# Two-layer transformer on one core: V emptied in slot 0, the swap ahead of the loads, the residual sum in slot 4, one normalisation over two banks, and another order of sums in layer two

### What is the reference?

```python
def layer0(x, t):                                    # 32 x 256 x 256
    nx = ada_rmsnorm(x, t, ...)                      # rms norm, scale and shift from the condition
    q, k, v = nx @ wq + bq, nx @ wk + bk, nx @ wv + bv
    q, k = rope(q), rope(k)
    probs = softmax(einsum('bshd,bthd->bhst', q, k) / sqrt(16))
    x = x + (probs @ v) @ wo + bo
    nx = ada_rmsnorm(x, t, ...)
    return x + (gelu(nx @ w_gate) * (nx @ w_up)) @ w_down     # 1024 hidden channels

def layer1(x, w):
    h = gamma(w) * layernorm(x) + beta(w)
    q, k, v = h @ Wqkv.T + bqkv
    h1 = (softmax(q @ k.T) / sqrt(256) @ v) @ Wp.T + bp + x
    return gamma(w) * layernorm(h1) + beta(w) + h1
```

### What was edited?

Seven things are moved or merged; the matmuls and their number stay.

- In a long step, ScalarE empties V (`take_v`) in slot 0 and no longer in slot 1 behind the copy of the rotated q and k.
- SyncE issues the half-swap of q and k of job i ahead of the loads of the input and of the residual. The store of the normalised rows moves to the next step.
- VectorE makes the residual sum (`add_res`) in slot 4, ahead of the maxima of slot 5; the statistics of the input move to slot 3, the shift of the closing norm (`shiftN`) to slot 6, and ScalarE's `scaleN` to slot 7.
- `norm_o` divides by the softmax sums with one reciprocal and one multiplication over two adjacent banks.
- In the short steps the banks 0, 1 and 2 become 1, 2 and 0 for the same names in the same order.
- In the short steps `attn_low` stands ahead of `qk1_lower` of the second half.
- In layer two, VectorE subtracts the mean and multiplies by the gain (`gainB`), ScalarE multiplies by the inverse deviation in slot 7 (`scale_row`), and GpSimd makes one sum instead of a product and a sum.

```diff
-SHORT_BANKS = {"mB": 2, "q0": 1, "o0": 2, "o1": 0, "q1": 1, "mA": 0, "oT": 2, "V": 0, "TA": 2, "out": 0}
+SHORT_BANKS = {"mB": 0, "q0": 2, "o0": 0, "o1": 1, "q1": 2, "mA": 1, "oT": 0, "V": 1, "TA": 0, "out": 1}
...
+            def gainB(j):
+
+                wait(dve, n.gs_loaded, j - B, 16, 16)
...
                 for tt in range(TT):
+                    V.scalar_tensor_tensor(out=x_ffn[:, tt, :], in0=mid_of(j)[:, tt, :], scalar=mv[1][:, tt, 0:1],
+                                           in1=gs[:, 0, :], op0=ALU.subtract, op1=ALU.mult).then_inc(n.scaledB, 1)
...
-                for tt in range(TT):
-                    o = bank(j, f"o{tt}")[:, :].rearrange("p (h c) -> p h c", c=32)
-                    wait(dve, n.o_turned, j, 2, tt + 1)
-                    V.reciprocal(rc[:, tt, :], o[:, :, HD]).then_inc(n.rc_made, 1)
...
+                first = bank_number(j, "o0")
+                o = d_banks[:, first:first + TT, :].rearrange("p t (h c) -> p (t h) c", c=32)
+                wait(dve, n.o_turned, j, 2, 2)
+                V.reciprocal(rc[:, :], o[:, :, HD]).then_inc(n.rc_made, 1)
+                wait(dve, n.rc_made, j, 1, 1)
+                V.scalar_tensor_tensor(out=attn[:, :, :].rearrange("p t (h c) -> p (t h) c", c=HD), in0=o[:, :, 0:HD],
...
                     if sl == 3:
                         if on(i - 2):
                             attn_low(i - 2)
-                        if on(i - 3, 0):
-                            gate_up(i - 3, 0)
                         if on(i - 4, 0):
                             moments(i - 4, 2, n.msN, False)
-                    if sl == 4:
-                        if on(i + 1, 1):
-                            qk1_lower(i + 1, 0)
                         if on(i + 2, 0):
                             sumsA(i + 2)
                             moments(i + 2, 0, n.msA, True)
                         if on(i - 3, 0):
+                            gate_up(i - 3, 0)
+                    if sl == 4:
+                        if on(i + 1, 1):
+                            qk1_lower(i + 1, 0)
+                        if on(i - 3, 0):
                             hid_lower(i - 3, 0)
                         if on(i + 1, 0):
                             times_cos(i + 1, 0)
-                        if on(i - 4, 0):
-                            shiftN(i - 4)
-                    if sl == 5:
                         if on(i - 2):
                             add_res(i - 2)
+                    if sl == 5:
+                        if on(i - 2, 0):
+                            sumsB(i - 2)
                         if on(i + 1, 0):
                             qk_lower(i + 1, 0)
                         if on(i - 3, 0):
                             gate_up(i - 3, 1)
-                        if on(i - 2, 0):
-                            sumsB(i - 2)
...
                     if sl == 5:
+                        if on(i - 2):
+                            attn_low(i - 2)
                         if on(i + 1):
                             qk1_lower(i + 1, 1)
-                        if on(i - 2):
-                            attn_low(i - 2)
                     if sl == 6 and on(i - 3):
-                        scaleB(i - 3)
+                        gainB(i - 3)
...
+            def scale_row(j):
+
+                wait(act, n.scaledB, j, 2, 2)
+                wait(act, n.rstdB, j, 1, 1)
+                for tt in range(TT):
+                    A(x_ffn[:, tt, :], x_ffn[:, tt, :], ACT.Copy, scale=rstd[1][:, tt:tt + 1]).then_inc(n.scaled_row, 1)
...
+                        if on(i):
+                            take_v(i)
                         if i == B - 1:
                             act.wait_ge(n.qk_made, 4 * B)
                             high_w1(0)
                     if sl == 1:
                         if on(i, 0):
                             qk_higher(i, 1)
-                        if on(i):
-                            take_v(i)
...
-                wait(pool, n.scaledB, j, 2, 2)
-                G.tensor_tensor(x_ffn[:, :, :], x_ffn[:, :, :], gs[:, 0:1, :].broadcast_to([P, TT, D]),
-                                ALU.mult).then_inc(n.scaled_row, 1)
-                wait(pool, n.scaled_row, j - B, 1, 1)
+                wait(pool, n.scaled_row, j - B, 2, 2)
...
             def long_step(i):
+                if on(i, 0) and i > 0:
+                    swap(i, 1)
                 if on(i + 2):
                     load_x(i + 2)
                 if on(i - 2):
                     load_res(i - 2)
-                if on(i, 0) and i > 0:
-                    swap(i, 1)
```

More of the change, by code:

```diff
@@ L169, in build_program @@
         zero = sb("zero", [P, TT])
-        rc = sb("rc", [P, TT, H])
+        rc = sb("rc", [P, TT * H])
         gs, x_out = qk_sw[:, 0], qk_sw[:, 1]
@@ L176, in build_program @@
         o_bank = ctx.enter_context(nc.psum_tensor("o_bank", [P, 512], F32))
-        d_bank = [ctx.enter_context(nc.psum_tensor(f"d_bank{k}", [P, 512], F32)) for k in range(3)]
+        d_banks = ctx.enter_context(nc.psum_tensor("d_banks", [P, 3, 512], F32))
+        d_bank = [d_banks[:, k, :] for k in range(3)]
         first_in = sem("first_in")
@@ L334, in o_turn @@
                 for tt in range(TT):
-                    o = take_bank(j, f"o{tt}", n.o_normed, 2 * j + tt + 1)
+                    o = take_bank(j, f"o{tt}", n.o_normed, j + 1)
                     for g in range(4):
@@ L346, in turn_attn @@
             def turn_attn(j):
-                wait(pe, n.o_normed, j, TT, TT)
+                wait(pe, n.o_normed, j, 1, 1)
                 turn_rows(take_bank(j, "oT", n.a_low, j + 1), attn, n.a_turned)
@@ L697, in scaleB @@
                 wait(dve, n.rstdB, j, 1, 1)
-                if on(j, 0):
-                    wait(dve, n.a_turned, j, 1, 1)
-                elif j == B:
+                wait(dve, n.a_turned, j, 1, 1)
+                for tt in range(TT):
+                    V.tensor_scalar(xn[:, tt, :], mid_of(j)[:, tt, :], rstd[1][:, tt:tt + 1], None,
+                                    ALU.mult).then_inc(n.scaledB, 1)
+            def gainB(j):
+                wait(dve, n.gs_loaded, j - B, 16, 16)
+                if j == B:
                     wait(dve, n.stored, B - 1, 16, 16)
@@ L734, in norm_o @@
                 wait(dve, n.a_turned, j - 1, 1, 1)
-                for tt in range(TT):
-                    o = bank(j, f"o{tt}")[:, :].rearrange("p (h c) -> p h c", c=32)
-                    wait(dve, n.o_turned, j, 2, tt + 1)
-                    V.reciprocal(rc[:, tt, :], o[:, :, HD]).then_inc(n.rc_made, 1)
[L739 to L743, removed]
+                first = bank_number(j, "o0")
[4 more added lines that the diff above has]
+                V.scalar_tensor_tensor(out=attn[:, :, :].rearrange("p t (h c) -> p (t h) c", c=HD), in0=o[:, :, 0:HD],
+                                       scalar=1.0 if on(j, 0) else D ** -0.5,
+                                       in1=rc[:, :].unsqueeze(2).broadcast_to([P, TT * H, HD]),
+                                       op0=ALU.mult, op1=ALU.mult).then_inc(n.o_normed, 1)
             def attn_low(j):
@@ L877, in long_step @@
                             gate_up(i - 3, 2)
+                        if on(i - 4, 0):
+                            shiftN(i - 4)
                     if sl == 7:
@@ L1147, in long_step @@
                             qk_higher(i + 1, 0)
-                        if on(i - 4, 0):
-                            scaleN(i - 4)
                         if on(i - 3, 0):
@@ L1156, in long_step @@
                     if sl == 7:
+                        if on(i - 4, 0):
+                            scaleN(i - 4)
                         if on(i - 2, 0):
@@ L1175, in short_step @@
                         norm_highA(i + 2)
+                    if sl == 7 and on(i - 3):
+                        scale_row(i - 3)
                     if on(i - 1):
@@ L1257, in rootB @@
                 wait(pool, n.scaledB, j - 1, 2, 2)
+                if on(j - 1, 1):
+                    wait(pool, n.scaled_row, j - 1 - B, 2, 2)
                 G.tensor_tensor(rstd[1][:, :], ms[1][:, :], mhalf[:, :], ALU.pow).then_inc(n.rstdB, 1)
@@ L1414, in long_step @@
                     load_res(i - 2)
-                if on(i, 0) and i > 0:
-                    swap(i, 1)
+                if on(i - 5, 0):
+                    store_norm(i - 5)
                 if on(i - 1):
@@ L1430, in long_step @@
                     build_stack(i + 1, 0)
-                if on(i - 4, 0):
-                    store_norm(i - 4)
             def short_step(i):
@@ L1438, in short_step @@
                     max_rows(i - 1, 1)
+                if i == SHORT:
+                    store_norm(i - 5)
                 if on(i - 4):
@@ L1450, in short_step @@
                     max_rows(i, 0)
-                if i == SHORT:
+                if on(i - 4, 0):
                     store_norm(i - 4)
```

### Where does the old version spend its time?

How to read it: one execution, slowest core, us unless ns; L and a number is a source line. 1 busy time by engine, 2 the same in 40 slices (tenths; PEclk the granted TensorE clock), 3 DMA queues, 4 the chain that set the end, 5 groups by cost and what they waited for, 6 DMA issues and landing times.

```text
span 2105.9 us, 45183 instructions
## 1 busy us (share of the span) xinstructions
PE 1850.1 (88%) x17232; PEld 1502.7 (71%) x17232; DVE 1506.2 (72%) x2613; ACT 1279.1 (61%) x2026; POOL 521.4 (25%) x425
## 2 busy tenths in 40 slices
PE   4568999989999999999998989998989898988986
PEld 4347878778777777877777877887666666666663
DVE  4546777777777777777677776676777777777774
ACT  2235666667567566666666756666666666666663
POOL 2322221222222222222122221001222222222224
PEclk9868999999999999999999999999999999999997
DMA  5344434444344344444443534444767676666762
GB/s 166 72 71 77 82 76 87 73 76 91 74 80 81 77 83 81 81 81 75 89 79 69 95 66 78 72 81 83 140 115 135 111 136 117 124 129 111 138 111 66
DMA packets 177158, 196.32 MB, mean 93 GB/s; under 512 B 21489, under 2 KB 146961, under 8 KB 176306
## 3 DMA queue, kind: packets, MB, share of 16 engines
q1 hardware_dynamic: 176946, 193.44, 48.9%
HBM read 49.60 MB, written 25.23 MB: 36 GB/s over the span
## 4 chain that ended last, share of the span: by engine, by line
PE 49%; issue 12%; DVE 11%; SPq 8%; ACT 8%; DMA 7%; POOL 5%; DVEq 0%; POOLq 0%; ACTq 0%
PE d_bank L258 10%; PE d_bank L260 8%; PE d_bank L259 8%; PE o_bank L328 7%; PE s_pair L303 7%; PE d_bank L264 6%; DMA qk_sw<-qk 6%; SPq L1369 5%; DVE mx L647 4%; PE t_pair L317 3%; POOL qk L1278 2%; ACT ath L1045 2%; DVE nmr L688 2%; DVE qk_hl L780 2%; ACT probs L1008 1%
## 5 line engine op out<-in xcount | busy, mean ns | idle before, releaser
L647 DVE TENSOR_REDUCE mx<-s_pair 128x4 f32<-128x1024 f32 x512 | 626.5, 1224 | 320.2 <-PE s_pair L303 319.9
L1008 ACT ACTIVATE probs<-t_pair 128x1024 f32<-128x1024 f32 x512 | 525.4, 1026 | 405.4 <-PE t_pair L317 403.5
L258 PE MATMUL d_bank<-nbh,wh 128*128 128x256 f32 x1024 | 306.7, 299 | 52.4 <-DVE x_mids L761 52.4
L303 PE MATMUL s_pair<-stack 48*128 48x256 f32 x2048 | 270.4, 344 | 51.7 <-DVE mx L647 30.1
L259 PE MATMUL d_bank<-nbh,wl 128*128 128x256 f32 x1024 | 293.4, 287 | 0.0
L260 PE MATMUL d_bank<-nbl,wh 128*128 128x256 f32 x1024 | 292.9, 286 | 0.0
L328 PE MATMUL o_bank<-probs,val 128*17 128x256 f32 x4096 | 288.7, 402 | 0.0
L303 PEld LDWEIGHTS s_pair<-stack 48*128 48x128 f32 x2048 | 161.3, 195 | 162.2 <-DVE mx L647 74.5
L258 PEld LDWEIGHTS d_bank<-nbh,wh 128*128 128x128 f32 x1024 | 197.5, 193 | 90.6 <-issue 86.1
L317 PE MATMUL t_pair<-stack 49*128 49x256 f32 x2048 | 214.4, 288 | 2.9 <-ACT probs L1008 2.7
L1274 POOL TENSOR_TENSOR qk_sw<-qk_sw,rope 128x512 f32<-128x512 f32 x64 | 112.1, 1752 | 409.2 <-DMA qk_sw<-qk 409.2
(11 more groups left out here) (126 smaller groups left out, 3888.3 us busy)
## 6 DMA issues: line engine op xcount, KB each, us to landing
stack<-qk_hl SPq DMA_DIRECT2D x768, 128.0 KB, 4.5
qk_sw<-qk SPq DMA_DIRECT2D x256, 64.0 KB, 2.2
x_in<-in_x SPq DMA_DIRECT2D x32, 256.0 KB, 2.7
x_res<-in_x SPq DMA_DIRECT2D x32, 256.0 KB, 3.0
mid<-x_ffn SPq DMA_DIRECT2D x32, 256.0 KB, 4.9
mid_n<-x_nrm SPq DMA_DIRECT2D x32, 256.0 KB, 4.8
x_in<-mid_n SPq DMA_DIRECT2D x32, 256.0 KB, 6.0
x_res<-mid SPq DMA_DIRECT2D x32, 256.0 KB, 4.5
```

The costliest lines, as they stand in the source:

```text
L258: mm(o, ah, bh, start=start and k == 0, stop=False, skip_group_check=True)
L303: last = mm(s_bank[par][:, q * S:(q + 1) * S], stack[p0:p0 + ROWS, r, sl, 0, q * P:(q + 1) * P], stack[p0:p0 + ROWS, r, sl, 1, :], start=T ...
L647: V.tensor_reduce(mx[:, half, :, s::HALF].rearrange("p q c -> p c q"), s_pair[:, :, :].rearrange("p c (q k) -> p c q k", q=TT), AX_X, ALU. ...
L1008: A(probs[:, g % 2, :, h:h + 2, :].rearrange("p k j q -> p j k q"), t_pair[:, :, :].rearrange("p c (k q) -> p c k q", k=TT), ACT.Exp, scal ...
```

### How long did it take before?

| | us |
|---|---|
| median of 3 runs | 2107.71 (2102.04 to 2112.26) |
| profiled execution, its own time | 2107.69 |
| its span | 2105.9 |
| TensorE matmul busy | 1850.1 (88%) |
| VectorE busy | 1506.2 (72%) |
| ScalarE busy | 1279.1 (61%) |
| GpSimd busy | 521.4 (25%) |
| longest chain: TensorE | 49% |
| longest chain: issue | 12% |
| longest chain: VectorE | 11% |
| longest chain: SyncE queue and DMA | 8% and 7% |

### Faster or slower?

New time over old: 0.9346, so faster.

The changed kernel takes 1973.49 us (median of 4 runs, 1964.23 to 1974.87), the kernel before 2109.99 us beside it (2102.04 to 2115.88). The ratio is 0.9346, with a 95% interval of 0.9309 to 0.9382: about 136 us less. The profiled execution is the shortest one; its span is 1962.4 us.

The account below looks back on a forecast made before the run. The prediction took TensorE, busy for 88% of the span, to set the pace. Some 90 us (long-step waits), 50 us (short-step wait) and 20 us (clock) made 160 us; about 70%, 113 us, gave 1995 us, range 1945 to 2050 us.

Parts of the forecast that it names:

- The low half of attention: Short steps: TensorE's wait for it, 48.0 us in 25 steps, would be mostly covered, worth some 50 us over 28 steps.
- The two waits of the long steps: Long steps: TensorE's waits for the residual sum and for V would go, worth some 90 us over 28 to 32 steps.
- The moved transfers lie off the path: Transfers moved by the change: claimed to lie off the path TensorE sets; no gain was put on them.
- The clock term: TensorE behind the residual-sum wait: a shorter pause should spare a stretch of slower matmul starts, 20 us in all.
- The costs that the prediction set against it: Tight queues: joint normalisation frees its first bank later; ScalarE has about 0.8 us more before a short step's last exponentials.
- strongest way to slower: ScalarE's scaling delays exponentials, joint normalisation the second gate: 1 us in each of 60 steps, 2165 us; chance of slower 0.05.
- The sum: Whole kernel: about 70% of 160 us counted on, 113 us, giving 1995 us.

### Why was the prediction right, and which of its terms were not?

**The time and the direction** were right: 1995 us forecast with a range of 1945 to 2050, 1973.49 measured. The main cause of the 136 us is that TensorE, the pacing engine, no longer stands at its PSUM banks behind wrongly ordered neighbours in the other queues. In the long steps its waits for the residual sum and for V went from 37.8 and 26.1 us in 20 steps to 0.9 us and nothing, in the short ones its wait for the low half of attention from 48.0 to 4.2 us in 25. A long step went from 40.22 to 37.50 us, a short one from 21.57 to 19.71. With only those three moves made in the kernel before (V emptied a slot earlier, the residual sum ahead of the maxima, the low half ahead of the second half of q and k), it took 2001.69 us, a ratio of 0.9463 where the whole change has 0.9346, so 113 of the 138 us that the ratio gives.

**The low half of attention**, forecast at some 50 us, was right in place, and as a wait also in size: without a fall of the clock a short step took 20.8 us with the wait and 19.05 us with this order alone changed, 1.75 us or 49 us in 28 steps. The clock comes on top. With this one order put back in the changed kernel, it took 2039.44 us (ratio 0.9639), some 62 us more. It is the largest single part.

**The two waits of the long steps**, forecast at some 90 us before a discount, were right as places and wrong as amounts that add up. With the residual sum put back behind the maxima, the wait was 1.69 us again and the step only 1.18 us longer (2006.69 us, ratio 0.9485); with V put back, 0.62 us longer (1984.30 us, ratio 0.9380). With both moved and the transfers and the closing norm left as they were, a long step fell only to 39.07 us, 1.15 us less, and 32 of them by 38.7 us, because waits for exponentials (0.64 us each), for the stack's transfer (0.66) and for the feed-forward sum (0.54) took their place. What V alone is worth is less sure than 0.62 us per step: the ratio gives 7 us for the whole kernel, 0.2 us per step.

**"The moved transfers lie off the path"** is the step that failed. With the swap back behind the two loads the kernel took 1997.82 us (ratio 0.9470), some 26 us more: the swap started 0.63 us after its data was ready, and the long step grew by 0.97 us. The place of the closing norm's scaling, which the prediction did not treat, is worth 0.61 us per long step: at its old place of ScalarE's queue (and its shift earlier on VectorE's) TensorE waited 14.0 us in 21 steps for exponentials. Undoing the four moves one by one costs 0.62 + 1.18 + 0.97 + 0.61 = 3.4 us per long step, more than the 2.72 us that the change gained, but by the ratios only 7 + 29 + 26 + 12 = 74 us, less than the 82 us by which 32 long steps together got shorter in the profiled executions. So whether the four overlap is not shown.

**The clock term**, estimated at 20 us, was about half of what the steps show. In the short steps before, TensorE's wait for the low half was 1.92 us each time; behind ten of 18 of them the clock fell, and those steps took 22.0 us, the other eight 20.8 us. That is 1.2 x 10 / 18 x 28 = 19 us. Among 20 long steps it fell in ten, nine times behind the wait for the residual sum and once behind that for V; those took 41.0 us in the mean, the others 39.6 us, which would be 1.4 x 10 / 20 x 31 = 22 us. Together some 40 us, an estimate, as the waits in the two kinds of long step differ too. The mean granted clock bounds it: it was 0.956 before and 0.979 after. Time at the lower level counts half, so the loss is (1 - 0.956) x 2105.9 = 93 us before and (1 - 0.979) x 1962.4 = 41 us after, 52 us apart. What is left after lies at the two ends of the kernel, as the clock is 1.00 from 200 to 1860 us. The Trainium skill's page "TensorE: Matmul & The Clock Gate", in its Terms, gives the penalty of the throttle by the same rule, the throttled time times the share of pulses left out. By that rule the 3.4 us at 0.50 to 0.52 behind a wait of 2.1 us would cost 1.7 us. The matmuls there start every 0.21 us instead of 0.12 us, which agrees; the short steps grew by less, 1.2 us, so part of such a loss is hidden.

**The costs that the prediction set against it** were real. Its strongest way to slower (ScalarE's new scaling holds up the exponentials, the joint normalisation the second gate, 1 us in each of 60 steps, 2165 us, where the sum gives 2168) came true in part. ScalarE's extra 0.93 us ahead of the last exponentials costs 0.63 us per short step: with the old layer-two norm in the changed kernel it took 1956.19 us (ratio 0.9277), some 15 us less. This part of the change is a loss. The joint normalisation shows a wait of 5.4 us in 16 steps for its bank in the long steps; it was not undone by itself, and what it gives or costs there in net stays open. In the short steps it gave nothing together with the bank renaming: 19.08 us with them and the old layer-two norm, 19.05 us with the three moves alone.

**The sum** came out near partly by luck, because its errors went opposite ways: 70% of 160 us was 113 us, and the three moves alone gave those 113 us, but in another split, with some 39 us in the long steps where 90 us were forecast for the two waits, and some 63 us in 27 short ones. The clock was put too low, and the transfers and the closing norm at nothing.

### What carries over to other kernels?

In a pipeline where one engine is 88% busy, look at what stands directly ahead of the instruction that frees its buffer, on whatever queue, DMA issue included, and exchange neighbours: of the 136 us, most came from order alone (113 us by three moves). Expect the steps to be worth less one by one than their waits (1.18 us for 1.69 us), and expect a new queue to take over when one is cleared; a work item that goes from an engine with room to one with a deadline (here the scaling, from GpSimd to ScalarE) is a cost even when it shortens its own chain. A repeated wait of about 2 us on TensorE can cost more than its length, as the granted clock drops behind some of them: the same wait of 1.92 us cost 1.75 us in a short step without a drop and 2.95 us in one with it.

### What did the runs show of the hardware that was not expected?

A VectorE operation on two elements per partition took 1.24 us in the kernel before. It is the shift of the closing norm, which stood between the cosine product and the residual sum. First its row in the timeline of the kernel before with that of GpSimd, then all of them in the long steps of the changed kernel, where it runs in slot 6 (count, min/median/max ns):

```profile
709.95 1.78 POOL L1274 TENSOR_TENSOR qk_sw<-qk_sw,rope 128x512 f32<-128x512 f32 x1 [0.69 <-DMA qk_sw<-qk]
...
710.52 1.24 DVE L688 SCALAR_TENSOR_TENSOR nmr<-mvn,rstdn 128x2 f32<-128x2 f32 x1
```

```profile
L689 DVE SCALAR_TENSOR_TENSOR nmr<-mvn,rstdn x21: 150/154/158, 329.3 to 1082.2; 128x2 f32<-128x2 f32 x21
```

It ended at 711.76 us, when the GpSimd product (709.95 to 711.73) ended; alone it takes 0.15 us. With the three moves alone, where the residual sum stands ahead of it, it took 0.65 us in the median. With the residual sum put back behind it and the maxima in the changed kernel, it took 1.24 us again. So by my estimate 1.24 - 0.15 = 1.1 us, more than half of the wait of 1.9 us for the residual sum, was this small operation standing behind a GpSimd instruction; a kernel in which it alone is moved was not run. The Trainium skill's page "SBUF — State Buffer", in its section "SBUF: two separate sides", describes this as an exclusive lock on a port pair that GpSimd shares with VectorE operations that have two SBUF inputs; this row has two such inputs (`mvn`, `rstdn`), and the trace agrees.
